# A state-space mixer on one core: the attention product with dt times x as weights on two column halves, turned back, and state products in plain 32 bits

## The chip, the core and the metric

The kernel runs on one core of one Trainium2 chip. The core has a matrix engine (TensorE, PE in the profile, with its weight loads as PEld), VectorE (DVE), ScalarE (ACT), GpSimd (POOL) and SyncE (SP, here for transfers alone). Each engine works through its own list in order, and the engines hand work to each other by semaphores. The metric is the device time of one execution in microseconds (us), the median of several runs.

## The reference, cut to what matters

Four sequences of 512 tokens are normalised, projected, sent through a short causal convolution, and then through a recurrence over 64 heads of 64 columns; groups of 8 heads share the matrices B and C (128 wide):

```
proj = einsum('bld,pd->blp', x, in_proj_w);  gate, hbc, dt = split(proj)
xBC = silu(conv(hbc));  x, B, C = split(xBC)
dt_p = softplus(dt + dt_bias);  dA = exp(dt_p * A);  dtx = dt_p * x
state = state * dA_t + dtx_t * B_t;  y_t = einsum('bhpn,bhn->bhp', state, C_t)      # per token
y = y + x * D;  yn = y * rsqrt(mean(y*y) + eps) * norm_weight * silu(gate)
out = einsum('bli,di->bld', yn, out_proj_w)
```

A second branch (four mixed streams with a Sinkhorn normalisation) gives a factor for the result. It lies in other parts of the kernel.

## The kernel before

The tokens go in two halves of 1024 (`mixer_block` runs twice), then `output_block` makes the output projection. A half has two sequences, and of each four chunks of 128 tokens: 8 chunks, numbered k = 0 to 7 so that the two sequences alternate. The outer loop is over 8 groups of 8 heads (512 columns).

A group has 20 slots, `s` = 0 to 19. In each slot TensorE projects one 128-column tile of weights against 512 tokens (`project`, 24 passes of fp32r data: high and low parts of both operands in three products for each of 8 steps). Slots 0 to 11 give x, B and C, which ScalarE and VectorE convolve; slots 12 to 19 give the gate. In the gate slots the recurrence runs chunk by chunk: slot 12+k starts chunk k (`start`: transposes of x and B, and the product of B and C) and multiplies chunk k-1 (`mult`). Chunk 7 is multiplied in slot 0 of the next group. In slots 0 to 7 of the next group the finished chunks are turned back to channels (`turn`).

For one chunk the work is: VectorE makes `attn` for 8 heads as differences of running sums (`diffs`, L706, eight instructions), ScalarE takes the exponent (`exps`, L511), VectorE multiplies by the masked B-C product (L719). `dtx` is dt times x (L715); the Pool makes `dtx_dec` from it (L351). TensorE's `mult` then makes three things: the attention product into `bank_y` (L947: for each head the weights are `attn` of 128x128, and 64 columns of `dtx` move), the product of C and the state into `bank_inter` (L951 to L953) for k from 2, and the chunk's addition to the state into `bank_state` (L956 to L958) for k to 5. The last two are split: ScalarE rounds each operand to a high part (`c_hi`, `st_hi`, `b_hi`, `dec_hi`), the Pool subtracts for the low parts (`c_lo`, `st_lo`, `b_lo`, `dec_lo`), and TensorE adds three products. L956 waits for `dec_lo`. VectorE's `after_mult` adds it up (`y`, `state`), ScalarE squares and scales (`square`, `scale_y`), the Pool makes the inverse root (`norm`).

The order is written out by hand. In a gate slot TensorE does `project(s)`, `mult(k-1)`, `start(k)`. VectorE does `diffs(k)`, the gate's silu, `after_mult(k-1)`, `after_start(k)`, and in even slots the low part of the next weight tile (`w_lo`, L662). ScalarE does the gate tile's tanh and copy (L498, L499, which wait for the slot's projection), `exps(k)`, in even slots the high part of the next weight tile (`w_hi`, L461), then the rounding, `square`, the copy of B, and `scale_y`. The Pool does the low parts of C and state, `norm(k-1)`, `dtx_dec`, and the low parts of B and `dtx_dec`.

Of the kernel before, what the change touches and what calls it, by code (L numbers as in the profile page):

```python
# [17 lines left out]
F32 = mybir.dt.float32  # L18
# [121 lines left out]
def mixer_block(nc, core, mix, half):  # L140
# [3 lines left out]
    with ExitStack() as ctx:  # L144
# [19 lines left out]
        b_hi, b_lo = sb("b_hi", [P, P], F32R), sb("b_lo", [P, P], F32R)  # L164
        dec_hi, dec_lo = sb("dec_hi", [P, GC], F32R), sb("dec_lo", [P, GC], F32R)
# [5 lines left out]
        c_hi, c_lo = sb("c_hi", [P, P], F32R), sb("c_lo", [P, P], F32R)  # L171
        st_hi, st_lo = sb("st_hi", [P, GC], F32R), sb("st_lo", [P, GC], F32R)
        y = sb("y", [P, GC])
        ssq = sb("ssq", [P, 2])
# [57 lines left out]
        started, multiplied, y_turned = sem("started"), sem("multiplied"), sem("y_turned")  # L232
        inter_step, y_done, state_step, state_done = sem("inter_step"), sem("y_done"), sem("state_step"), sem("state_done")
        squared, nvar_done, rstd_done, yn_done = sem("squared"), sem("nvar_done"), sem("nrstd_done"), sem("yn_done")
        gated = sem("gated")
        inter_hi, inter_lo = sem("inter_hi"), sem("inter_lo")
        dec_high, dec_low = sem("dec_high"), sem("dec_low")
# [108 lines left out]
        def _(pool):  # L346
            def decayed(g, k):

                pool.wait_ge(dtx_done, NT * g + k + 1)
                need(pool, dec_low, MOVES * g + k)  # L350
                pool.tensor_tensor(heads(dtx_dec[:, :]), heads(dtx[:, k % 2, :]),  # L351
                                   per_head(mix.decay, k, g), ALU.mult).then_inc(dec_done, 1)

            def decayed_low(g, k):
                pool.wait_ge(b_copied, MOVES * g + k + 1)
                pool.tensor_tensor(b_lo[:, :], b_tok[:, :], b_hi[:, :].bitcast(F32), ALU.subtract)
                pool.wait_ge(dec_high, MOVES * g + k + 1)
                pool.tensor_tensor(dec_lo[:, :], dtx_dec[:, :], dec_hi[:, :].bitcast(F32),
                                   ALU.subtract).then_inc(dec_low, 1)

            def inter_low(g, k):

                pool.wait_ge(inter_hi, (NT - SEQS) * g + k - SEQS + 1)
                toks = slice(chunk_tile(k) * P, (chunk_tile(k) + 1) * P)
                pool.tensor_tensor(c_lo[:, :], xbc[:, XT + 1, toks], c_hi[:, :].bitcast(F32), ALU.subtract)
                pool.tensor_tensor(st_lo[:, :], state[:, k % 2, :], st_hi[:, :].bitcast(F32),
                                   ALU.subtract).then_inc(inter_lo, 1)
# [59 lines left out]
            def step(g, first, last):  # L427
                if first:
                    for t in range(NT):
                        mix_streams(t)  # L430
                    pool.wait_ge(cum_stored, 16)
                for s in range(SLOTS):
                    before, mult, _ = tail_of(g, s, first)
                    if mult is not None:
                        norm(before, mult)
                    if START <= s:
                        k = s - START
                        if k >= SEQS:
                            inter_low(g, k)
                        if k:  # L440
                            norm(g, k - 1)
                        if k < MOVES:
                            decayed(g, k)
                            decayed_low(g, k)
# [11 lines left out]
        def _(act):  # L456
# [56 lines left out]
            def b_tokens(g, k):  # L513
                act.wait_ge(bc_done, NT * g + k + 1)
                need(act, multiplied, NT * g + k)
                need(act, dec_low, MOVES * g + k)
                act.activation(b_tok[:, :], bank_bg[:, 0:P], ACT.Copy)
                act.activation(b_hi[:, :], bank_bg[:, 0:P], ACT.Copy).then_inc(b_copied, 1)

            def decayed_high(g, k):  # L520
                act.wait_ge(dec_done, MOVES * g + k + 1)
                need(act, multiplied, NT * g + k)
                act.activation(dec_hi[:, :], dtx_dec[:, :], ACT.Copy).then_inc(dec_high, 1)
# [6 lines left out]

            def inter_high(g, k):

                act.wait_ge(multiplied, NT * g + k)
                act.wait_ge(state_done, MOVES * g + k - SEQS + 1)
                toks = slice(chunk_tile(k) * P, (chunk_tile(k) + 1) * P)
                act.activation(c_hi[:, :], xbc[:, XT + 1, toks], ACT.Copy)
                act.activation(st_hi[:, :], state[:, k % 2, :], ACT.Copy).then_inc(inter_hi, 1)
# [56 lines left out]
            def step(g, first, last):  # L594
                for s in range(SLOTS):
                    before, mult, _ = tail_of(g, s, first)
                    if first:
                        early(s)
                    if s < START:
                        split_next_hi(g, s, last)  # L600
                    if s < CONV_SLOTS:
                        tap(g, s)
                        if s:
                            tanh(g, s - 1)
                    else:
# [12 lines left out]
                    if START <= s:  # L618
                        k = s - START
                        exps(g, k)  # L620
                        split_next_hi(g, s, last)
                        if k < NT - 2:
                            load_cum(g, k + 2)
                        if k >= SEQS:
# [7 lines left out]
                        if k < MOVES:  # L632
                            decayed_high(g, k)
# [18 lines left out]
            groups(act, step)  # L652
            square(GROUPS - 1, NT - 1)
# [4 lines left out]
        def _(dve):  # L658
# [66 lines left out]
            def after_mult(g, k):  # L725
# [15 lines left out]
                dve.wait_ge(inter_step, at + 1)  # L741
                dve.tensor_tensor(yk, yk, bank_y[:, :], ALU.add).then_inc(inter_step, 1)
# [162 lines left out]
        def _(pe):  # L905
# [34 lines left out]
            def mult(g, k):  # L940
                t = chunk_tile(k)
                pe.wait_ge(attn_done, NT * g + k + 1)
# [3 lines left out]
                for h in range(HPG):  # L946
                    mm = pe.matmul(bank_y[:, h * HD:(h + 1) * HD], attn[:, k % 2, h, :],  # L947
                                   dtx[:, k % 2, h * HD:(h + 1) * HD], start=True, stop=True)
                if k >= SEQS:
                    pe.wait_ge(inter_lo, (NT - SEQS) * g + k - SEQS + 1)  # L950
                    pe.matmul(bank_inter[:, :], c_hi[:, :], st_hi[:, :], start=True, stop=False)  # L951
                    pe.matmul(bank_inter[:, :], c_hi[:, :], st_lo[:, :], start=False, stop=False)
                    mm = pe.matmul(bank_inter[:, :], c_lo[:, :], st_hi[:, :], start=False, stop=True)  # L953
                if k < MOVES:
                    pe.wait_ge(dec_low, MOVES * g + k + 1)
                    pe.matmul(bank_state[:, :], b_hi[:, :], dec_hi[:, :], start=True, stop=False)  # L956
                    pe.matmul(bank_state[:, :], b_hi[:, :], dec_lo[:, :], start=False, stop=False)
                    mm = pe.matmul(bank_state[:, :], b_lo[:, :], dec_hi[:, :], start=False, stop=True)  # L958
                mm.then_inc(multiplied, 1)

# [87 lines left out]
            def step(g, first, last):  # L1048
                for s in range(SLOTS):
# [16 lines left out]
                    if turn_k is not None:  # L1066
                        turn(before, turn_k)
                    if START <= s:
# [3 lines left out]
                        start(g, k)  # L1072

            front()
            groups(pe, step)
            for k in range(NT):
                if k == DRAIN:
                    mult(GROUPS - 1, NT - 1)
                turn(GROUPS - 1, k, True)
# [429 lines left out]
```

## Time and profile before

| what | value |
|---|---|
| three runs | 3214.03 to 3216.81 us, median 3215.78 us |
| profiled execution, first to last instruction | 3213.0 us |
| mixer blocks, first to last attention product | 128.6 to 2461.2 us |
| TensorE busy | 3077.2 us, 96% |
| VectorE busy | 2594.7 us, 81% |
| ScalarE busy | 1327.1 us, 41% |
| GpSimd busy | 859.8 us, 27% |
| granted TensorE clock, mean | 0.986 of full |

A timeline row gives the start in us, the duration in us (of a merged row from the first start to the last end), engine, line, operation, out<-in, shapes and the number of instructions merged; in brackets stands idle time of the engine before it and what ended it. A TensorE pass outlasts its issue: the next one starts before it ends. A plain 32-bit product stands as two instructions.

### The profile page before, as it was taken

The page shows a single profiled execution, that of the slowest core. Times are in us where ns is not written, and L with a number is a line of the kernel's source. Part 1 is how long each engine was busy: PE and PEld are TensorE (multiplying, and loading weights), DVE is VectorE, ACT ScalarE, POOL GpSimd, SP SyncE. Part 2 cuts the span into 40 slices and gives each one's busy share as a digit, 9 for nine tenths or more (in the row PEclk, how much of TensorE's full clock was granted, in tenths as well). Part 3 has the DMA queues.
Part 4 walks back from the last instruction along what each step waited for, and adds up shares of the span by engine and source line. Part 5 has one row for each costly group of instructions (what it writes and reads, how often), then busy time and mean ns, then how long its engine had stood idle before and what let it go on. Part 6 is the DMA issues. An engine that isn't in the chain of part 4 may idle for free. (4 is left out here: it accounts for less than half of the span.)

```text
span 3213.0 us, 48127 instructions
## 1 busy us (share of the span) xinstructions
PE 3077.2 (96%) x15240; PEld 2569.4 (80%) x15240; DVE 2594.7 (81%) x4252; ACT 1327.1 (41%) x2274; POOL 859.8 (27%) x899
## 2 busy tenths in 40 slices
PE   8999999999999997999999999999997999999998
PEld 6888888888888886888888887888886788887786
DVE  7888797979788887897878878797977887668777
ACT  3444343534444443453444435353533323233443
POOL 3423140504232242441322314050513000001112
PEclk9999999999999998999999999999998999999999
DMA  3322212231322213323222221213122343456564
GB/s 134 111 82 84 79 66 85 66 98 59 100 68 88 82 63 121 118 66 95 66 93 79 79 85 65 85 66 93 64 92 83 136 146 139 147 179 220 203 215 174
DMA packets 168072, 335.17 MB, mean 104 GB/s; under 512 B 14192, under 2 KB 84976, under 8 KB 167920
## 3 DMA queue, kind: packets, MB, share of 16 engines
q1 hardware_dynamic: 140880, 246.95, 24.1%
q10 hardware_dynamic: 22944, 71.84, 6.3%
q0 software_dynamic: 4096, 14.68, 1.2%
q8 instruction: 56, 0.92, 0.1%
q14 instruction: 96, 0.79, 0.1%
HBM read 288.85 MB, written 44.56 MB: 104 GB/s over the span
## 5 line engine op out<-in xcount | busy, mean ns | idle before, releaser
L919 PE MATMUL bank<-x_hi,w_hi 128*128 128x512 f32 x2560 | 1026.8, 401 | 0.5 <-DVE acc L680 0.5
L921 PE MATMUL bank<-x_hi,w_lo 128*128 128x512 f32 x2560 | 1000.4, 391 | 0.0
L920 PE MATMUL bank<-x_lo,w_hi 128*128 128x512 f32 x2560 | 997.6, 390 | 0.0
L680 DVE SCALAR_TENSOR_TENSOR acc<-bank,conv_w,acc 128x511 f32<-128x511 f32 (+2 forms) x576 | 431.1, 748 | 315.4 <-ACT acc L477 287.9
L921 PEld LDWEIGHTS bank<-x_hi,w_lo 128*128 128x128 f32 x2560 | 481.0, 188 | 104.3
L920 PEld LDWEIGHTS bank<-x_lo,w_hi 128*128 128x128 f32 x2560 | 482.9, 189 | 92.8
L919 PEld LDWEIGHTS bank<-x_hi,w_hi 128*128 128x128 f32 x2560 | 482.8, 189 | 92.1 <-issue 1.3
L1428 PE MATMUL bank<-wo_hi,y_hi 128*128 128x512 f32 x1024 | 401.8, 392 | 26.3 <-DVE wo_lo L1295 23.0
L1429 PE MATMUL bank<-wo_lo,y_hi 128*128 128x512 f32 x1024 | 399.9, 391 | 0.0
L1430 PE MATMUL bank<-wo_hi,y_lo 128*128 128x512 f32 x1024 | 399.7, 390 | 0.0
L477 ACT ACTIVATE acc<-bank,tap_par 128x512 f32<-128x512 f32 x192 | 149.1, 776 | 597.3 <-PE bank L921 575.3
L351 POOL TENSOR_TENSOR dtx_dec<-dtx,decay 128x512 f32<-128x512 f32 x96 | 138.5, 1443 | 958.6 <-DVE dtx L715 958.6
L706 DVE TENSOR_SCALAR attn<-cum_b,cum 128x128 f32<-128x128 f32 x1024 | 378.3, 439 | 0.0
L1239 ACT ACTIVATE y_hi<-y_raw 128x1024 fp32r<-128x1024 f32 x128 | 135.7, 1060 | 398.6 <-PE bank L1430 283.0
L1294 DVE TENSOR_TENSOR y_lo<-y_raw,y_hi 128x1024 fp32r<-128x1024 f32 x128 | 169.6, 1325 | 153.4 <-ACT wo_hi L1240 153.0
L947 PEld LDWEIGHTS bank<-dtx,attn 128*128 128x128 f32 x2048 | 248.5, 192 | 17.4 <-DVE attn L719 7.8
L1428 PEld LDWEIGHTS bank<-wo_hi,y_hi 128*128 128x128 f32 x1024 | 193.1, 189 | 72.9 <-DVE wo_lo L1295 28.6
L947 PE MATMUL bank<-dtx,attn 128*128 128x64 f32 x2048 | 243.2, 272 | 7.0 <-DVE attn L719 7.0
L662 DVE TENSOR_TENSOR w_lo<-w_raw,w_hi 128x1024 fp32r<-128x1024 f32 x160 | 210.0, 1312 | 46.0 <-ACT w_hi L461 46.0
L1430 PEld LDWEIGHTS bank<-wo_hi,y_lo 128*128 128x128 f32 x1024 | 193.1, 189 | 40.5
L1429 PEld LDWEIGHTS bank<-wo_lo,y_hi 128*128 128x128 f32 x1024 | 193.2, 189 | 39.6
L541 ACT ACTIVATE yn<-y,nrstd 128x512 f32<-128x512 f32 x128 | 92.5, 723 | 231.5 <-POOL nrstd L376 231.5
(180 smaller groups left out, 4351.7 us busy)
## 6 DMA issues: line engine op xcount, KB each, us to landing
w_raw<-in_w_in SPq DMA_DIRECT2D x160, 512.0 KB, 3.6
cum_b<-cum_scratch ACTq DMA_DIRECT2D x128, 512.0 KB, 3.7
y_raw<-y_scratch SPq DMA_DIRECT2D x128, 512.0 KB, 3.3
y_scratch<-gate SPq DMA_DIRECT2D x128, 256.0 KB, 2.4
wo_raw<-in_w_out SPq DMA_DIRECT2D x128, 256.0 KB, 3.5
xbc<-in_x SPq DMA_DIRECT2D x16, 512.0 KB, 4.0
yn<-in_x SPq DMA_DIRECT2D x16, 512.0 KB, 3.6
o_sb<-in_x POOLq DMA_DIRECT2D x16, 512.0 KB, 6.5
```

Source lines behind the costliest of these rows:

```text
L477: act.activation(acc[:, s % 2, :], bank_proj[s % 2][:, :], ACT.Identity, bias=tap_par[:, m, 1:2], scale=tap_par[:, m, 0:1]).then_inc(tap_d ...
L662: dve.tensor_tensor(w_lo[m % 2][:, :, :], w_raw[:, m % 2, :, :], w_hi[m % 2][:, :, :].bitcast(F32), ALU.subtract).then_inc(w_split, 1)
L680: dve.scalar_tensor_tensor(acc[:, s % 2, back:], bank_proj[s % 2][:, 0:SEQ - back], mix.conv_w[:, g, m, 3 - back:4 - back], acc[:, s % 2, ...
L706: op = dve.tensor_scalar(attn[:, k % 2, h, :], cum_b[:, k % 2, h, :], mix.cum[:, chunk_tile(k), bass.ds(g * HPG + h, 1)], 0.0, ALU.subtrac ...
L919: pe.matmul(out, w_hi[m % 2][:, k, :], hi, start=(k == 0), stop=False)
L920: pe.matmul(out, w_hi[m % 2][:, k, :], lo, start=False, stop=False)
L921: mm = pe.matmul(out, w_lo[m % 2][:, k, :], hi, start=False, stop=(k == KT - 1))
L947: mm = pe.matmul(bank_y[:, h * HD:(h + 1) * HD], attn[:, k % 2, h, :], dtx[:, k % 2, h * HD:(h + 1) * HD], start=True, stop=True)
L1294: dve.tensor_tensor(y_lo[j][:, :], y_raw[:, j, :], y_hi[j][:, :].bitcast(F32), ALU.subtract)
L1428: pe.matmul(bank[t][:, :], y_hi[j][:, toks], w_hi[j][:, :], start=first, stop=False)
L1429: pe.matmul(bank[t][:, :], y_hi[j][:, toks], w_lo[j][:, :], start=False, stop=False)
L1430: mm = pe.matmul(bank[t][:, :], y_lo[j][:, toks], w_hi[j][:, :], start=False, stop=last)
```

## The change

The attention product exchanges its operands: the weights are now the 64 columns of `dtx` of a head, and `attn` (128 columns) moves. The result is y transposed, 64 channels by 128 tokens; even heads go to the lower, odd heads to the upper 64 partitions of `bank_y`, that is to the two column halves of the array. ScalarE copies it to `y_t` (`keep_y`), and TensorE turns it back into `bank_y` with four transposes (`back`), for which VectorE now waits (`y_back`). The products with the state, and those that add to it, take the 32-bit operands as they are, one plain product in place of three split ones, and all high and low parts of these operands go, on ScalarE and on the Pool.

```diff
@@ POOL, decayed and what follows
-                need(pool, dec_low, MOVES * g + k)
+                need(pool, multiplied, NT * g + k)
...
-            def decayed_low(g, k):          # b_lo, dec_lo
-            def inter_low(g, k):            # c_lo, st_lo
...
@@ ACT
-                act.activation(b_tok[:, :], bank_bg[:, 0:P], ACT.Copy)
-                act.activation(b_hi[:, :], bank_bg[:, 0:P], ACT.Copy).then_inc(b_copied, 1)
-            def decayed_high(g, k):         # dec_hi
-            def inter_high(g, k):           # c_hi, st_hi
+                act.activation(b_tok[:, :], bank_bg[:, 0:P], ACT.Copy).then_inc(b_copied, 1)
+            def keep_y(g, k):
+                act.wait_ge(y_made, NT * g + k + 1)
+                need(act, y_back, NT * g + k)
+                act.activation(y_t[:, :], bank_y[:, :], ACT.Copy).then_inc(y_kept, 1)
...
                     if mult is not None:
+                        keep_y(before, mult)
                         square(before, mult)
...
-                        if k >= SEQS:
-                            inter_high(g, k)
                         if k:
+                            keep_y(g, k - 1)
                             square(g, k - 1)
@@ DVE, after_mult
                 if k < SEQS:
+                    dve.tensor_copy(state[:, k % 2, :], bank_state[:, :]).then_inc(state_done, 1)
                     dve.wait_ge(dx_done, NT * g + k + 1)
+                    dve.wait_ge(y_back, NT * g + k + 1)
                     dve.tensor_tensor(yk, bank_y[:, :], dx[:, :], ALU.add).then_inc(y_done, 1)
-                    dve.tensor_copy(state[:, k % 2, :], bank_state[:, :]).then_inc(state_done, 1)
                     return
...
                 dve.wait_ge(inter_step, at + 1)
+                dve.wait_ge(y_back, NT * g + k + 1)
                 dve.tensor_tensor(yk, yk, bank_y[:, :], ALU.add).then_inc(inter_step, 1)
@@ PE, mult
-                    mm = pe.matmul(bank_y[:, h * HD:(h + 1) * HD], attn[:, k % 2, h, :],
-                                   dtx[:, k % 2, h * HD:(h + 1) * HD], start=True, stop=True)
+                    rows, cols = slice((h % 2) * HD, (h % 2 + 1) * HD), slice((h // 2) * P, (h // 2 + 1) * P)
+                    mm = pe.matmul(bank_y[rows, cols], dtx[:, k % 2, h * HD:(h + 1) * HD],
+                                   attn[:, k % 2, h, :], start=True, stop=True)
+                mm.then_inc(y_made, 1)
                 if k >= SEQS:
-                    pe.wait_ge(inter_lo, (NT - SEQS) * g + k - SEQS + 1)
...
+                    pe.wait_ge(state_done, MOVES * g + k - SEQS + 1)
+                    mm = pe.matmul(bank_inter[:, :], xbc[:, XT + 1, toks], state[:, k % 2, :], start=True, stop=True)
                 if k < MOVES:
-                    pe.wait_ge(dec_low, MOVES * g + k + 1)
...
+                    pe.wait_ge(b_copied, MOVES * g + k + 1)
+                    pe.wait_ge(dec_done, MOVES * g + k + 1)
+                    mm = pe.matmul(bank_state[:, :], b_tok[:, :], dtx_dec[:, :], start=True, stop=True)
                 mm.then_inc(multiplied, 1)
+            def back(g, k):
+                pe.wait_ge(y_kept, NT * g + k + 1)
+                for c in range(XT):
+                    mm = pe.transpose(bank_y[:, c * P:(c + 1) * P], y_t[:, c * P:(c + 1) * P], core.ident[:, :])
+                mm.then_inc(y_back, 1)
@@ PE, step
                     if turn_k is not None:
                         turn(before, turn_k)
+                    if mult_k is not None:
+                        back(before, mult_k)
...
                         start(g, k)
+                        if k:
+                            back(g, k - 1)
```

On TensorE, in the gate slot that multiplies chunk 2 and starts chunk 3, the rows between two projections stood so (`bank` is any accumulator, a count x8 is one product for each head):

```order
L947 MATMUL bank<-dtx,attn 128x64 x8
L951 MATMUL bank<-st_hi,c_hi 128x512
L952 MATMUL bank<-st_lo,c_hi 128x512
L953 MATMUL bank<-st_hi,c_lo 128x512
L956 MATMUL bank<-dec_hi,b_hi 128x512
L957 MATMUL bank<-dec_lo,b_hi 128x512
L958 MATMUL bank<-dec_hi,b_lo 128x512
L935 MATMUL bank<-ident,xbc 128x128 x4
L936 MATMUL bank<-ident,xbc 128x128
L937 MATMUL bank<-xbc 128x128
```

and stand so in the changed kernel (its line numbers):

```order
L918 MATMUL bank<-attn,dtx 64x128 x8
L923 MATMUL bank<-state,xbc 128x512
L927 MATMUL bank<-dtx_dec,b_tok 128x512
L904 MATMUL bank<-ident,xbc 128x128 x4
L905 MATMUL bank<-ident,xbc 128x128
L906 MATMUL bank<-xbc 128x128
L934 MATMUL bank<-ident,y_t 128x128 x4
```

Six split passes have become two plain products, and the four transposes of `back` (L934) stand last, between the start of chunk 3 and the next projection.

On ScalarE, in the even slot 14 (chunk 2 starts, chunk 1 is multiplied), the rows were:

```order
L498 ACTIVATE th<-bank 128x512
L499 ACTIVATE gate<-bank,norm_w 128x512
L511 ACTIVATE attn<-attn 128x1024
L461 ACTIVATE w_hi_0<-w_raw 128x1024
L505 DMA cum_b<-cum_scratch 128x1024
L536 ACTIVATE c_hi<-xbc 128x128
L537 ACTIVATE st_hi<-state 128x512
L528 ACTIVATE yn,ssq<-y 128x512
L517 ACTIVATE b_tok<-bank 128x128
L518 ACTIVATE b_hi<-bank 128x128
L541 ACTIVATE yn<-y,nrstd 128x512
L523 ACTIVATE dec_hi<-dtx_dec 128x512
```

and are:

```order
L476 ACTIVATE th<-bank 128x512
L477 ACTIVATE gate<-bank,norm_w 128x512
L489 ACTIVATE attn<-attn 128x1024
L439 ACTIVATE w_hi_0<-w_raw 128x1024
L483 DMA cum_b<-cum_scratch 128x1024
L499 ACTIVATE y_t<-bank 128x512
L504 ACTIVATE yn,ssq<-y 128x512
L494 ACTIVATE b_tok<-bank 128x128
L509 ACTIVATE yn<-y,nrstd 128x512
```

The new copy to `y_t` (L499) stands where the rounding of C and state stood, behind the exponent and the weight split; four roundings are gone.

## Rows read from the trace of the kernel before

**Rows 1.** The page's busy table: busy us, share of the span, instructions.
```profile
PE 3077.2 (96%) x15240; PEld 2569.4 (80%) x15240; DVE 2594.7 (81%) x4252; ACT 1327.1 (41%) x2274; POOL 859.8 (27%) x899
```

**Rows 2.** Waits of TensorE: us in total, times, longest us.
```profile
PE bank L956 <- POOL dec_lo L358: 52.8, 57, 1.5
```

**Rows 3.** Timeline of TensorE: starts of attention products and of `turn`, one group.
```profile
715.43 1.89 PE L947 MATMUL bank<-dtx,attn 128*128 128x64 f32 x16
...
732.87 1.89 PE L947 MATMUL bank<-dtx,attn 128*128 128x64 f32 x16
...
775.40 1.89 PE L947 MATMUL bank<-dtx,attn 128*128 128x64 f32 x16
...
784.11 1.89 PE L947 MATMUL bank<-dtx,attn 128*128 128x64 f32 x16
...
786.59 0.60 PE L969 MATMUL bank<-ident,yn 128*128 128x128 f32 x4
...
792.50 0.60 PE L969 MATMUL bank<-ident,yn 128*128 128x128 f32 x4
```

**Rows 4.** Timeline of TensorE: one middle slot from its attention product on.
```profile
743.51 1.89 PE L947 MATMUL bank<-dtx,attn 128*128 128x64 f32 x16
745.22 0.48 PE L951 MATMUL bank<-st_hi,c_hi 128*128 128x512 f32 x1
...
746.67 0.49 PE L956 MATMUL bank<-dec_hi,b_hi 128*128 128x512 f32 x1 [0.51 <-POOL dec_lo L358]
...
747.46 0.60 PE L935 MATMUL bank<-ident,xbc 128*128 128x128 f32 x4
...
748.15 0.47 PE L919 MATMUL bank<-x_hi,w_hi 128*128 128x512 f32 x1
```

**Rows 5.** Timeline of VectorE in the middle slots, and differences beside an idle Pool.
```profile
741.68 1.21 DVE L719 TENSOR_TENSOR attn<-attn,bc 128x1024 f32<-128x1024 f32 x1
...
743.41 3.67 DVE L706 TENSOR_SCALAR attn<-cum_b,cum 128x128 f32<-128x128 f32 x8
...
748.96 0.68 DVE L742 TENSOR_TENSOR y<-y,bank 128x512 f32<-128x512 f32 x1
...
751.66 1.52 DVE L719 TENSOR_TENSOR attn<-attn,bc 128x1024 f32<-128x1024 f32 x1
...
753.70 1.21 DVE L662 TENSOR_TENSOR w_lo<-w_raw,w_hi 128x1024 fp32r<-128x1024 f32 x1
...
776.52 1.65 DVE L706 TENSOR_SCALAR attn<-cum_b,cum 128x128 f32<-128x128 f32 x8
```

**Rows 6.** Timeline of the Pool beside them.
```profile
743.53 1.05 POOL L351 TENSOR_TENSOR dtx_dec<-dtx,decay 128x512 f32<-128x512 f32 x1
...
745.33 1.29 POOL L358 TENSOR_TENSOR dec_lo<-dtx_dec,dec_hi 128x512 fp32r<-128x512 f32 x1 [0.33 <-ACT dec_hi L523]
...
780.06 0.47 POOL L365 TENSOR_TENSOR c_lo<-xbc,c_hi 128x128 fp32r<-128x128 f32 x1 [4.52 <-ACT st_hi L537]
```

**Rows 7.** Timeline of TensorE: plain 32-bit products before the groups.
```profile
67.18 1.02 PE L1018 MATMUL bank<-attn,causal 128*128 128x512 f32 x2
68.04 1.02 PE L1020 MATMUL bank<-attn,dx 128*128 128x512 f32 x2
```

**Rows 8.** Timeline of ScalarE in the middle slots.
```profile
734.95 0.58 ACT L498 ACTIVATE th<-bank 128x512 f32<-128x512 f32 x1
...
735.99 1.06 ACT L511 ACTIVATE attn<-attn 128x1024 f32<-128x1024 f32 x1
...
747.12 1.06 ACT L511 ACTIVATE attn<-attn 128x1024 f32<-128x1024 f32 x1 [0.81 <-DVE attn L706]
...
748.09 1.04 ACT L461 ACTIVATE w_hi<-w_raw 128x1024 fp32r<-128x1024 f32 x1
...
749.24 0.62 ACT L537 ACTIVATE st_hi<-state 128x512 fp32r<-128x512 f32 x1
```

More of the change, by code:

```diff
@@ L162, in mixer_block @@
         b_tok = sb("b_tok", [P, P])
-        b_hi, b_lo = sb("b_hi", [P, P], F32R), sb("b_lo", [P, P], F32R)
-        dec_hi, dec_lo = sb("dec_hi", [P, GC], F32R), sb("dec_lo", [P, GC], F32R)
         dtx = sb("dtx", [P, 2, GC])
@@ L169, in mixer_block @@
         state = sb("state", [P, SEQS, GC])
-        c_hi, c_lo = sb("c_hi", [P, P], F32R), sb("c_lo", [P, P], F32R)
-        st_hi, st_lo = sb("st_hi", [P, GC], F32R), sb("st_lo", [P, GC], F32R)
         y = sb("y", [P, GC])
+        y_t = sb("y_t", [P, GC])
         ssq = sb("ssq", [P, 2])
@@ L232, in mixer_block @@
         started, multiplied, y_turned = sem("started"), sem("multiplied"), sem("y_turned")
+        y_made, y_kept, y_back = sem("y_made"), sem("y_kept"), sem("y_back")
         inter_step, y_done, state_step, state_done = sem("inter_step"), sem("y_done"), sem("state_step"), sem("state_done")
@@ L235, in mixer_block @@
         gated = sem("gated")
-        inter_hi, inter_lo = sem("inter_hi"), sem("inter_lo")
-        dec_high, dec_low = sem("dec_high"), sem("dec_low")
         stored = [sem("stored0"), sem("stored1")]
@@ L349, in decayed @@
                 pool.wait_ge(dtx_done, NT * g + k + 1)
-                need(pool, dec_low, MOVES * g + k)
+                need(pool, multiplied, NT * g + k)
                 pool.tensor_tensor(heads(dtx_dec[:, :]), heads(dtx[:, k % 2, :]),
                                    per_head(mix.decay, k, g), ALU.mult).then_inc(dec_done, 1)
-            def decayed_low(g, k):
[L355 to L359, printed above, removed]
-            def inter_low(g, k):
[L363 to L367, printed above, removed]
             def norm(g, k):
@@ L437, in step @@
                         k = s - START
-                        if k >= SEQS:
-                            inter_low(g, k)
                         if k:
@@ L443, in step @@
                             decayed(g, k)
-                            decayed_low(g, k)
             pool.memset(eps[:, :], NORM_EPS).then_inc(constants, 1)
@@ L515, in b_tokens @@
                 need(act, multiplied, NT * g + k)
-                need(act, dec_low, MOVES * g + k)
-                act.activation(b_tok[:, :], bank_bg[:, 0:P], ACT.Copy)
-                act.activation(b_hi[:, :], bank_bg[:, 0:P], ACT.Copy).then_inc(b_copied, 1)
-            def decayed_high(g, k):
-                act.wait_ge(dec_done, MOVES * g + k + 1)
-                need(act, multiplied, NT * g + k)
-                act.activation(dec_hi[:, :], dtx_dec[:, :], ACT.Copy).then_inc(dec_high, 1)
+                act.activation(b_tok[:, :], bank_bg[:, 0:P], ACT.Copy).then_inc(b_copied, 1)
[3 more added lines that the diff above has]
+                act.activation(y_t[:, :], bank_y[:, :], ACT.Copy).then_inc(y_kept, 1)
             def square(g, k):
@@ L529, in square @@
                                accum_out=ssq[:, k % 2:k % 2 + 1]).then_inc(squared, 1)
-            def inter_high(g, k):
[L533 to L537, printed above, removed]
             def scale_y(g, k):
@@ L631, in step @@
                             scale_y(g, k - 1)
-                        if k < MOVES:
-                            decayed_high(g, k)
             for t in range(NT):
@@ L652, in _ @@
             groups(act, step)
+            keep_y(GROUPS - 1, NT - 1)
             square(GROUPS - 1, NT - 1)
@@ L941, in mult @@
                 t = chunk_tile(k)
+                toks = slice(t * P, (t + 1) * P)
                 pe.wait_ge(attn_done, NT * g + k + 1)
@@ L946, in mult @@
                 for h in range(HPG):
-                    mm = pe.matmul(bank_y[:, h * HD:(h + 1) * HD], attn[:, k % 2, h, :],
-                                   dtx[:, k % 2, h * HD:(h + 1) * HD], start=True, stop=True)
+                    rows, cols = slice((h % 2) * HD, (h % 2 + 1) * HD), slice((h // 2) * P, (h // 2 + 1) * P)
+                    mm = pe.matmul(bank_y[rows, cols], dtx[:, k % 2, h * HD:(h + 1) * HD],
+                                   attn[:, k % 2, h, :], start=True, stop=True)
+                mm.then_inc(y_made, 1)
                 if k >= SEQS:
-                    pe.wait_ge(inter_lo, (NT - SEQS) * g + k - SEQS + 1)
-                    pe.matmul(bank_inter[:, :], c_hi[:, :], st_hi[:, :], start=True, stop=False)
-                    pe.matmul(bank_inter[:, :], c_hi[:, :], st_lo[:, :], start=False, stop=False)
-                    mm = pe.matmul(bank_inter[:, :], c_lo[:, :], st_hi[:, :], start=False, stop=True)
+                    pe.wait_ge(state_done, MOVES * g + k - SEQS + 1)
+                    mm = pe.matmul(bank_inter[:, :], xbc[:, XT + 1, toks], state[:, k % 2, :], start=True, stop=True)
                 if k < MOVES:
-                    pe.wait_ge(dec_low, MOVES * g + k + 1)
-                    pe.matmul(bank_state[:, :], b_hi[:, :], dec_hi[:, :], start=True, stop=False)
-                    pe.matmul(bank_state[:, :], b_hi[:, :], dec_lo[:, :], start=False, stop=False)
-                    mm = pe.matmul(bank_state[:, :], b_lo[:, :], dec_hi[:, :], start=False, stop=True)
+                    pe.wait_ge(b_copied, MOVES * g + k + 1)
+                    pe.wait_ge(dec_done, MOVES * g + k + 1)
+                    mm = pe.matmul(bank_state[:, :], b_tok[:, :], dtx_dec[:, :], start=True, stop=True)
                 mm.then_inc(multiplied, 1)
+            def back(g, k):
[3 more added lines that the diff above has]
+                mm.then_inc(y_back, 1)
             def turn(g, k, drain=False):
@@ L1078, in _ @@
                     mult(GROUPS - 1, NT - 1)
+                    back(GROUPS - 1, NT - 1)
                 turn(GROUPS - 1, k, True)
```

1 line of the change is left out of this document (removed).

## The prediction

> **What bounds the kernel now.** Three views, in this order. The busy table [rows 1]: TensorE is 96% busy, VectorE 81%. The waits of TensorE [rows 2]: in the mixer its one repeated wait is L956, for the Pool's `dec_lo`, 52.8 us in 57 waits. Then the timeline of one group's chunk slots, since shares say nothing of one stage. I call T(k) the start of the attention product (L947) in slot k, the slot that projects gate tile slot 12+k and multiplies chunk k-1. In the group at 709 us [rows 3] the first two such slots (k=1, 2) take 732.87-715.43 = 17.44 us, the four in the middle (k=3 to 6) 775.40-732.87 = 42.53, or 10.63 each, k=7 takes 8.71, and from the last product (chunk 7, in the next group's slot 0) to the second turn 792.50-784.11 = 8.39. Together 77.07 us; this stretch comes 16 times (2 halves of 8 groups). All that the change can move lies in it: the conv slots and the output block keep their instructions.
>
> In the middle slots TensorE is not alone. In [rows 4] the products take 743.51 to 746.67 and the L956 start waits; in [rows 5] VectorE goes from attn (741.68) to the differences (743.41) with no gap, and the eight differences take 3.67 us beside a busy Pool, where they take 1.65 us beside an idle one (776.52; the Pool's next work starts at 780.06). The reason stands in [rows 5, 6]: `dtx_dec` holds the Pool from 743.53 to 744.58 and `dec_lo` to 746.62, and VectorE's operations on SBUF alone stand still meanwhile. So the slot of 10.6 us is a loop over VectorE, Pool, ScalarE and TensorE, and taking TensorE work out of it shortens it only as far as the next loop lets it.
>
> **TensorE's own work, part by part.** Plain 32-bit product: a 128x512 one is two passes, and L1018 to L1020 is 68.04-67.18 = 0.86 us [rows 7], 0.43 a pass. A split product takes 0.77 now: in [rows 3] attention and inter products together last 786.59-784.11 = 2.48, and the attention part is 745.22-743.51 = 1.71 [rows 4]. So each of the 192 state and inter products costs 0.09 us more, 17 us of TensorE time.
> Attention product: 16 passes (8 heads, two each) of 64 moving columns take those 1.71 us, 0.107 a pass. Afterwards the moving operand has 128 columns: a quarter of 0.43 is again 0.107. If the two column halves run beside each other, the second pass of a head lies beside the first of the next, and 16 passes take the time of 9: A = 0.96 us. If they don't, A = 1.71. No row shows a half-array product, so both ends stand; I take 0.96, since the two heads share neither weights, columns nor output partitions. Going over to the half array and back costs between nothing and 0.16 us each time, the part of a pass that outlasts its issue (1.02 less two passes of 0.43 [rows 7]); I take nothing, as the change from split to plain products at 743.51 shows no gap in TensorE's row [rows 4], and keep the other end as a rival.
> Transposes back: four like L935's, 0.60 with their tail [rows 4], so 0.44 of issue; new on TensorE in each of 128 multiplications, 56 us.
> The wait for `dec_lo` goes: the Pool's chain loses `b_lo`, `dec_lo` and ScalarE's `dec_hi` between, over 2 us, and `dtx_dec` is made while the next projection runs.
> On TensorE alone this is -128*0.75 (attention, -96), +17, +56, -53, so -76 us. If that were the path the time would be 3140. I think it is not.
>
> **The new wait.** `back` needs `y_kept`, made by ScalarE's `keep_y`. On ScalarE `keep_y(k-1)` stands behind the gate tile's tanh and copy, behind `exps(k)` and, in even slots, behind the weight split. And `exps(k)` waits for VectorE's differences of chunk k, which stand behind everything that VectorE does for the chunk before. Queued behind `back` on TensorE is the whole next projection (5.46 us); behind VectorE's wait for `y_back` stand y, dtx, attn and the next differences. This closes a loop. Its length, from rows:
> four transposes with their tail 0.60 [rows 4]; from VectorE's y+bank (748.96) to attn (751.66) 2.70; attn to the differences 743.41-741.68 = 1.73; the differences 1.65 plus some 0.80 in which `dtx_dec` (1.05, less what VectorE overlaps) holds them, 2.45 [rows 5, 6]; exps to the next 0.97 (747.12 to 748.09); the copy 0.62 (like `st_hi`) [rows 8]; three hand-overs, 0.23 (the difference to exps one is 0.04; the others I estimate at 0.1 from the same rows). Sum 9.30. An even slot adds the weight split on ScalarE, 1.04 less the 0.09 by which the next one starts early (as exps does), 0.95: **10.25**. An odd slot adds VectorE's `w_lo`, which stands between the two slots, 1.21 less 0.07, 1.14: **10.44**. In slot 7 no `dtx_dec` is made: 9.64.
>
> There is a second floor, from T on ScalarE: the projection's tail to T+0.2 (0.16 [rows 7] and a hand-over), tanh and gate copy 1.04 (734.95 to 735.99), exps 0.97, in even slots 0.95, copy 0.62: `back` starts at T+2.9 or T+3.85 [rows 8]. `back` and the projection up to the next product are 792.50-786.59 = 5.91 [rows 3]. So no odd slot is under 8.8 us and no even one under 9.76. TensorE's own floor is A + 0.86 n + 0.69 (start, 748.15-747.46) + 5.91, with n = 1 or 2 products.
>
> **Sum, A = 0.96, slot by slot, the latest of the three floors.** k=1: 9.0 (ScalarE 8.8, the differences a little later); k=2: 9.76 (ScalarE; TensorE's own 8.4); k=3: 9.3 (TensorE); k=4: 10.25; k=5: 10.44; k=6: 10.25 (loop); k=7: 9.64 (loop); the next group's slot 0, where `turn` stands ahead of `back` and hides the copy: 0.96+0.86+0.44+5.91 = 8.17. Together 76.81 against 77.07: -0.26 us. The middle four gain 2.3 us, the edges (k=1, 2, 7) give 2.2 back, slot 0 gains 0.2. Times 16 this is -4 us. The profiled execution spans 3213.0, the median of the three runs is 3215.78; I take the sum off the median, as both hold the same 16 stretches: **3212 us**: no change that can be told. (About 0.2%, 6.4 us, is what a measurement of this kernel can tell from none.)
>
> **The rivals.**
> *Column halves don't overlap* (slower). A = 1.71 adds to the slots that TensorE bounds: k=1 9.2, k=3 10.1, slot 0 8.92; the loop slots stay. Sum 78.56, +1.5 a group, +24 us: 3240. For it: no row shows half-array products side by side. Against: the loads hide today, two 512-column passes with their loads take 0.86, which is the moving columns alone [rows 7]. It decides from A above about 1.3. The Trainium skill ("TensorE: Matmul & The Clock Gate", Part 3, The mechanism) says that a weight load overlaps running matmuls only when row groups differ, which is not so in [rows 7] on the full array; no run here shows halves.
> *Every going over drains TensorE in full.* Up to 2 times 0.16 in k=3 and slot 0 (elsewhere the wait absorbs it): +0.3 to +0.6 a group, 3217 to 3222, still no change. For it: the passes before and after the product use the full array. The Trainium skill ("TensorEngine Tiling (Array Packing)", Key Properties) states that a change of tiling mode drains the engine; no trace row here can show it.
> *TensorE is the path after all* (faster). If ScalarE gets to `keep_y` before TensorE reaches `back`, the -76 us come in whole or half: 3140 to 3178. Against: exps starts only at 747.12, 3.6 us after T = 743.51 [rows 4, 8], and TensorE would be at `back` at T+3.4.
> *The loop is shorter than I make it*, because `dtx_dec` falls behind the differences: 0.8 less in k=4 to 6: but k=4 and 6 stop at ScalarE's floor of 9.76, so 0.5+0.8+0.5, -1.8 a group: 3183. Against: the Pool's chain starts with y, at a fixed place in the loop.
> *TensorE's clock* falls in the new waits: by the floors above they are 0.6 to 1.4 us, below today's longest of 1.5 [rows 2], so I give it nothing.
>
> **How the numbers follow.** Forecast 0.40 (its own range 3203 to 3222, mostly within 0.2%, some of it below); no overlap 0.22; full drain 0.18; TensorE the path 0.06; shorter loop 0.10; other 0.04. Faster: 0.14 of the forecast, both fast rivals and 0.01, 0.31. Slower: the first rival, 0.03 of the forecast, 0.04 of the drain, 0.03 of the rest, 0.32. The same: 0.37. The range reaches to both sides until 2 in 10 are out: 3196 to 3242.
>
> **What would show it.** TensorE waits in `back` for ScalarE's `y_t`, 80 to 110 us in all, longest in k=2, 5 and 7; k=2 grows from 8.7 to 9.8 and k=7 from 8.7 to 9.6; the middle slots fall to 10.3; the differences take 1.7 to 2.5 us; 16 passes from 0.96 to 1.2 us. It is wrong if there is no wait before `back`, if k=3 is above 9.9 (no overlap), or if the clock falls in each group.

## The result and the profile after

The changed kernel takes 3205.03 us (median of 11 runs, 3198.69 to 3208.5) beside 3213.42 us for the kernel before in the same comparison. The ratio is 0.9971, 95% interval 0.9962 to 0.9980: faster by 0.29%. The profiled execution spans 3204.1 us, 8.9 less than before. 3212 us was forecast; the time lies in the forecast's own range, but just on the faster side of the 0.2% bound, to which that case gave 0.14.

The page's busy table after [rows 1 before]; columns are busy us, share of the span, instructions:

```profile
span 3204.1 us, 48155 instructions
PE 3085.1 (96%) x15560; PEld 2456.6 (77%) x15560; DVE 2445.9 (76%) x4252; ACT 1254.1 (39%) x2018; POOL 490.3 (15%) x515
```

The Pool lost 370 us of work and VectorE 149; TensorE's grew by 8. The waits of TensorE (us in total, times, longest) have this line where L956 stood [rows 2]:

```profile
PE bank L934 <- ACT y_t L499: 35.9, 76, 0.9
```

The wait for `dec_lo` is gone and the one for `y_t` has come. TensorE's timeline of the group at 709 us (L918 is the attention product, L923 and L927 the plain state products, L904 to L906 `start`, L934 `back`) [rows 3, 4]:

```profile
708.74 0.60 PE L904 MATMUL bank<-ident,xbc 128*128 128x128 f32 x4
...
715.09 1.09 PE L918 MATMUL bank<-attn,dtx 128*64 128x128 f32 x16
...
724.15 1.09 PE L918 MATMUL bank<-attn,dtx 128*64 128x128 f32 x16
...
726.69 0.39 PE L906 MATMUL bank<-xbc 128*128 128x128 f32 x2
727.87 0.66 PE L934 MATMUL bank<-ident,y_t 128*128 128x128 f32 x4 [0.80 <-ACT y_t L499]
...
733.95 1.09 PE L918 MATMUL bank<-attn,dtx 128*64 128x128 f32 x16
734.97 1.12 PE L923 MATMUL bank<-state,xbc 128*128 128x512 f32 x2
735.93 1.02 PE L927 MATMUL bank<-dtx_dec,b_tok 128*128 128x512 f32 x2
736.79 0.60 PE L904 MATMUL bank<-ident,xbc 128*128 128x128 f32 x4
737.23 0.27 PE L905 MATMUL bank<-ident,xbc 128*128 128x128 f32 x1
737.34 0.39 PE L906 MATMUL bank<-xbc 128*128 128x128 f32 x2
737.56 0.60 PE L934 MATMUL bank<-ident,y_t 128*128 128x128 f32 x4
...
743.57 1.09 PE L918 MATMUL bank<-attn,dtx 128*64 128x128 f32 x16
...
753.69 1.09 PE L918 MATMUL bank<-attn,dtx 128*64 128x128 f32 x16
```

From one L918 to the next is a slot. In slot k=2 (from 724.15) `back` begins 1.18 us after L906, in k=3 (from 733.95), which has no wait, 0.22 after it. Slot by slot, from the starts of L947 before and L918 after in this group:

| slot | before | forecast | after |
|---|---|---|---|
| k=1 | 8.71 | 9.0 | 9.06 |
| k=2 | 8.73 | 9.76 | 9.80 |
| k=3 | 10.64 | 9.3 | 9.62 |
| k=4 | 10.21 | 10.25 | 10.12 |
| k=5 | 11.20 | 10.44 | 10.32 |
| k=6 | 10.48 | 10.25 | 10.10 |
| k=7 | 8.71 | 9.64 | 9.67 |
| next slot 0, to the second turn | 8.39 | 8.17 | 8.34 |
| sum | 77.07 | 76.81 | 77.03 |

The shape is the forecast one: the middle slots give, the edges take, the group stays. ScalarE's timeline in slot k=5 shows the new chain [rows 8]:

```profile
753.80 0.60 ACT L476 ACTIVATE th<-bank 128x512 f32<-128x512 f32 x1
754.29 0.68 ACT L477 ACTIVATE gate<-bank,norm_w 128x512 f32<-128x512 f32 x1
756.33 1.06 ACT L489 ACTIVATE attn<-attn 128x1024 f32<-128x1024 f32 x1 [1.35 <-DVE attn L673]
...
757.30 0.58 ACT L499 ACTIVATE y_t<-bank 128x512 f32<-128x512 f32 x1
```

The attention product was over by 754.8, and the copy of its result stands behind an exponent that waits 1.35 us for VectorE. VectorE in the same slot [rows 5], and the Pool [rows 6]:

```profile
751.00 1.22 DVE L686 TENSOR_TENSOR attn<-attn,bc 128x1024 f32<-128x1024 f32 x1
752.13 0.68 DVE L688 TENSOR_TENSOR dx<-bank,d_all 128x512 f32<-128x512 f32 x1
752.73 1.21 DVE L629 TENSOR_TENSOR w_lo<-w_raw,w_hi 128x1024 fp32r<-128x1024 f32 x1
753.87 2.43 DVE L673 TENSOR_SCALAR attn<-cum_b,cum 128x128 f32<-128x128 f32 x8
...
758.69 0.69 DVE L711 TENSOR_TENSOR y<-y,bank 128x512 f32<-128x512 f32 x1 [0.57 <-PE bank L934]
```

```profile
752.86 1.99 POOL L347 TENSOR_TENSOR dtx_dec<-dtx,decay 128x512 f32<-128x512 f32 x1
```

The differences take 2.43 us (3.67 before), and VectorE then waits for `back`: the loop is closed.

**Where the 8.9 us are.** From the starts of the attention products over the whole span:

| stretch | before | after | difference |
|---|---|---|---|
| start to first product | 128.58 | 128.79 | +0.21 |
| seven full groups, first half | 1027.04 | 1026.30 | -0.74 |
| last group, first half, product 0 to 7 | 67.85 | 65.29 | -2.56 |
| to the first product of the second half | 140.04 | 139.07 | -0.97 |
| seven full groups, second half | 1027.94 | 1026.61 | -1.33 |
| last group, second half, product 0 to 7 | 67.78 | 65.30 | -2.48 |
| last product to the end | 753.8 | 752.7 | -1.0 |

Fourteen of the sixteen groups give 2 us together; the last groups of the two halves give 5, and the stretches behind them 2. The timeline of VectorE in the first half's last slot, before and then after:

```profile
1219.80 1.69 DVE L749 TENSOR_TENSOR y<-y,dx 128x512 f32<-128x512 f32 x1
...
1222.20 1.21 DVE L719 TENSOR_TENSOR attn<-attn,bc 128x1024 f32<-128x1024 f32 x1
```

```profile
1217.70 0.69 DVE L718 TENSOR_TENSOR y<-y,dx 128x512 f32<-128x512 f32 x1
...
1219.11 1.21 DVE L686 TENSOR_TENSOR attn<-attn,bc 128x1024 f32<-128x1024 f32 x1
```

and TensorE's last attention product of that half, before and after:

```profile
1223.47 2.29 PE L947 MATMUL bank<-dtx,attn 128*128 128x64 f32 x16 [3.51 <-DVE attn L719]
```

```profile
1220.38 1.09 PE L918 MATMUL bank<-attn,dtx 128*64 128x128 f32 x16 [2.63 <-DVE attn L686]
```

There the path runs through VectorE: `y` plus `dx` takes 0.69 in place of 1.69, and the product's wait falls by 0.9. The Pool's low parts caused the 1.69, as two of the kernels below show (VectorE of state_only, where they are gone and the attention product is as before, then of attn_only, which keeps them):

```profile
1197.22 0.69 DVE L706 TENSOR_TENSOR y<-y,dx 128x512 f32<-128x512 f32 x1
```

```profile
1279.72 1.49 DVE L763 TENSOR_TENSOR y<-y,dx 128x512 f32<-128x512 f32 x1
```

This last slot takes 6.97 us in state_only and 7.82 in attn_only; it was 7.80 before.

### The profile page after: what moved, and what is told of

It is laid out like the page before. It is cut to its first block and busy times, and to the rows that moved or that the text cites. A ratio compares the mean times of both kernels' runs of the same rounds, so it can differ in the third digit from the quotient of the medians.

```text
span 3204.1 us, 48155 instructions
## 1 busy us (share of the span) xinstructions
PE 3085.1 (96%) x15560; PEld 2456.6 (77%) x15560; DVE 2445.9 (76%) x4252; ACT 1254.1 (39%) x2018; POOL 490.3 (15%) x515
## 5 line engine op out<-in xcount | busy, mean ns | idle before, releaser
L673 DVE TENSOR_SCALAR attn<-cum_b,cum 128x128 f32<-128x128 f32 x1024 | 274.9, 338 | 0.0
L353 POOL TENSOR_TENSOR nvar<-ssq,eps 128x1 f32<-128x1 f32 x128 | 126.2, 986 | 915.3 <-ACT yn L504 915.3
L629 DVE TENSOR_TENSOR w_lo<-w_raw,w_hi 128x1024 fp32r<-128x1024 f32 x160 | 200.9, 1256 | 46.0 <-ACT w_hi L439 46.0
L504 ACT ACTIVATE yn<-y 128x512 f32<-128x512 f32 x128 | 81.0, 632 | 342.6 <-DVE y L718 291.6
```

The source lines that it names most:

```text
L629: dve.tensor_tensor(w_lo[m % 2][:, :, :], w_raw[:, m % 2, :, :], w_hi[m % 2][:, :, :].bitcast(F32), ALU.subtract).then_inc(w_split, 1)
L673: op = dve.tensor_scalar(attn[:, k % 2, h, :], cum_b[:, k % 2, h, :], mix.cum[:, chunk_tile(k), bass.ds(g * HPG + h, 1)], 0.0, ALU.subtrac ...
```

## The experiments

Two theories. **Mine:** the state half frees the loop, the attention half saves little on TensorE, and the late place of `keep_y` on ScalarE gives the gain back. **The rival:** the loop through VectorE and the Pool, or the half-column products, keep the kernel slow wherever the copy stands.

**One half of the change alone: state_only.** Plain state products, all split parts gone, attention as before.

```diff
-                    pe.matmul(bank_state[:, :], b_hi[:, :], dec_hi[:, :], start=True, stop=False)
...
+                    mm = pe.matmul(bank_state[:, :], b_tok[:, :], dtx_dec[:, :], start=True, stop=True)
-                            decayed_low(g, k)
-                            inter_low(g, k)
-                            inter_high(g, k)
-                            decayed_high(g, k)
```

> The state products plain as in the change, the attention product as before (weights attn, no copy to y_t, no transposes back, no wait for them). Theory (the change is two halves of opposite sign: plain state products free the Pool and with it VectorE's differences; the attention half only puts a new wait in the place of the old one): no loop over ScalarE is left, TensorE bounds every slot: two-product slots 1.71+1.72+0.69+5.56 = 9.7 us, one-product slots 8.8, slot 0 8.5, in all 73.7 us a group against 77.1 before; differences at 2.0 to 2.5 us; about 3154 us. Rival (the gain comes from the attention product on column halves, the plain products only cost 0.09 us each): slower than the kernel before by up to 17 us less the old wait, 3180 to 3230.

Measured: 3164.1 us, ratio 0.9846 (0.9826 to 0.9866). The group's slots are 8.90, 8.90, four of 9.75, 8.90 and 8.58. VectorE's timeline there:

```profile
731.69 2.44 DVE L663 TENSOR_SCALAR attn<-cum_b,cum 128x128 f32<-128x128 f32 x8
...
735.90 0.69 DVE L692 TENSOR_TENSOR y<-bank,exp_cum 128x512 f32<-128x512 f32 x1 [1.17 <-PE bank L913]
```

VectorE now waits for TensorE: the loop is off the path, though each plain product costs TensorE more than the split one. The rival's 3180 and more falls. The time is 10 us above the theory's 3154, as each slot is 0.05 to 0.1 longer than it has. The whole change, 41 us slower than this, gives back most of what its state half brings.

**The other half alone: attn_only.** Attention on column halves with the late copy; state products split as before. The transposed y is kept in the buffer of `dtx`; for this the copy also waits until the Pool has read `dtx`, for which ScalarE stands idle nowhere in this run.

```diff
+                act.activation(dtx[:, k % 2, :], bank_y[:, :], ACT.Copy).then_inc(y_kept, 1)
...
+                    mm = pe.matmul(bank_y[rows, cols], dtx[:, k % 2, h * HD:(h + 1) * HD],
+                                   attn[:, k % 2, h, :], start=True, stop=True)
```

> The attention product on column halves with copy and transposes back as in the change, the state products split as before (y transposed is kept in the buffer of dtx that is free by then, for room). Theory: the Pool's low parts go on holding VectorE's differences (3 to 3.7 us), these lie in the new loop to the copy, and the loop is 11.0 to 11.5 us in the middle slots; about 80.7 us a group, some 3270 us, slower than before. Rival (the attention half is where the gain is): TensorE has 0.75 us less and 0.44 us more in each of 128 multiplications, some 3173 us.

Measured: 3326.13 us, ratio 1.0347 (1.0330 to 1.0365), 56 us above what I expected. The waits of TensorE:

```profile
PE bank L981 <- ACT dtx L531: 106.5, 108, 1.3
PE bank L972 <- POOL dec_lo L359: 53.2, 78, 1.6
```

Both waits stand side by side. The sign was foreseen, the size not: slots k=4 to 6 take mostly 11.7 to 11.9 us where I had 11.0 to 11.5. The timelines say which chain sets them. From `back` at 938.12 the way goes over VectorE's y plus bank (938.88), its attn (941.85) and the differences (944.72, 3.67 us long), the exponent that has waited for these (948.42) and the copy (949.39) to the next `back` at 950.02, 11.90 us later. This is the prediction's loop with 3.67 for the differences in place of 2.45 and 2.97 from y to attn in place of 2.70: 11.74 in an even slot and 11.93 in an odd one, against 11.72 and 11.89 measured. The wait for `dec_lo` lies beside it. Why k=1 and 2 take 10.2 to 10.3 stays open.

**The copy moved: keep_early.** The changed kernel with `keep_y` ahead of `exps` and the weight split.

```diff
                         k = s - START
+                        if k:
+                            keep_y(g, k - 1)
                         exps(g, k)
                         split_next_hi(g, s, last)
...
                         if k:
-                            keep_y(g, k - 1)
                             square(g, k - 1)
```

> The changed kernel with the copy to y_t moved ahead of the exponent (and of the weight split) on ScalarE, nothing else. Theory (the wait before the transposes back is the place of the copy behind exponent and differences): the copy ends by T+2.0 us, before TensorE has started the chunk, the wait goes, two-product slots stand at 9.6, one-product slots at 8.8, slot 0 at 8.3: 73.2 us a group, some 3145 us. Rival (the middle slots are bound by VectorE's own work or by TensorE, and the wait only shows it): no change, 3200 to 3210; VectorE's wait for the transposes back would go and another one come.

Measured: 3145.9 us, ratio 0.9791 (0.9775 to 0.9807): the fastest kernel of the study. ScalarE, then TensorE, in one of its slots:

```profile
728.31 0.68 ACT L477 ACTIVATE gate<-bank,norm_w 128x512 f32<-128x512 f32 x1
728.88 0.60 ACT L499 ACTIVATE y_t<-bank 128x512 f32<-128x512 f32 x1
729.36 1.07 ACT L489 ACTIVATE attn<-attn 128x1024 f32<-128x1024 f32 x1
```

```profile
727.71 1.09 PE L919 MATMUL bank<-attn,dtx 128*64 128x128 f32 x16
...
731.10 0.39 PE L907 MATMUL bank<-xbc 128*128 128x128 f32 x2
731.32 0.60 PE L935 MATMUL bank<-ident,y_t 128*128 128x128 f32 x4
...
737.33 1.09 PE L919 MATMUL bank<-attn,dtx 128*64 128x128 f32 x16
```

The copy ends 1.84 us before `back`, `back` starts 0.22 after L907, and no line for `y_t` is left among the waits. All slots are TensorE's own, 8.76 with one state product and 9.62 with two. So the copy's place alone costs the change 59 us, about 3.9 in each group (its seven slots take 64.76 instead of 68.69).

**Between the two places: keep_mid.** `keep_y` behind `exps`, ahead of the weight split.

```diff
                         exps(g, k)
+                        if k:
+                            keep_y(g, k - 1)
                         split_next_hi(g, s, last)
...
-                            keep_y(g, k - 1)
```

> The changed kernel with the copy to y_t moved ahead of the weight split on ScalarE, but left behind the exponent. The weight split stands there in even slots alone. Theory (differences, exponent and weight split stand one after the other ahead of the copy): the even slots lose the 0.95 us of the split as far as TensorE's own floor allows: k=2 from 9.77 to 8.8, k=4 and 6 from 10.1 to 9.62; the odd slots k=5 and 7 stay at 10.3 and 9.5, since there the differences and the exponent alone make the wait; 2.0 us a group less, some 3173 us. Rival (the wait comes from how long the ScalarE is busy, not from the differences that the exponent waits for): odd slots fall as well, and the time comes to that of the kernel with the copy in front, 3146 us.

Measured: 3172.49 us, ratio 0.9871 (0.9854 to 0.9887). Its wait:

```profile
PE bank L935 <- ACT y_t L499: 15.4, 30, 0.9
```

The even slots fall to TensorE's own time, k=2 to 8.85 and k=4 and 6 to 9.62; the odd ones stay, k=5 at 10.32 and k=7 at 9.70, so the rival falls. The weight split ahead of the copy is worth 33 us, the exponent ahead of it 27. Both parts of the prediction's loop are there.

**The pairs apart: halves_apart.** The even heads first, then the odd ones, so that neighbouring products share a column half.

```diff
-                for h in range(HPG):
+                for h in (0, 2, 4, 6, 1, 3, 5, 7):
```

> The changed kernel with the heads of the attention product in the order 0, 2, 4, 6, 1, 3, 5, 7, so that neighbours lie in the same column half. Theory (two passes run beside each other only where neighbours lie in different halves): 16 passes take 1.6 to 1.75 us in place of 1.0; slots that TensorE bounds grow by 0.7 (k=1 9.4, k=3 10.3, slot 0 9.1), the loop slots hardly; 79 us a group, some 3235 us. Rival (which neighbours stand together does not matter, or the product lies under the wait everywhere): 16 passes at 1.0 us and 3205 us, or passes at 1.7 us and still 3205.

Measured: 3226.09 us, ratio 1.0035 (1.0023 to 1.0047), 21 above the changed kernel. TensorE's timeline:

```profile
739.56 1.58 PE L918 MATMUL bank<-attn,dtx 128*64 128x128 f32 x16
741.07 1.13 PE L923 MATMUL bank<-state,xbc 128*128 128x512 f32 x2
```

From the product to the next one it is 1.51 us, against 1.02 in the order of the change and 1.71 before. So the pairs do run side by side, and their order matters; but 1.51 lies between my 1.6 to 1.75 and full overlap. The starts of the single passes, which keep an even 0.11 us within a half, say why: the odd heads' passes begin at 740.05, while the even heads still have three to start (740.16, 740.27 and 740.37), so the two halves overlap in the middle. Of the slots, only k=1, k=3 and slot 0 grow (to 9.25, 10.1 and 8.82); those that wait keep their length, and the wait for `y_t` shrinks to 5.3 us in 17 waits.

**The attention half with an early copy: attn_early.** As attn_only, with `keep_y` ahead of `exps`.

```diff
+                        if k:
+                            keep_y(g, k - 1)
                         exps(g, k)
...
-                            keep_y(g, k - 1)
```

> The attention half of the change alone (state products split as before), with the copy to y_t ahead of the exponent, as in the kernel that lost the new wait. Theory (on TensorE the attention half exchanges 1.7 us for 1.0 of passes, 0.3 of going over and 0.44 of transposes, and is worth nothing; what bounds the middle slots is the loop over the Pool's low parts): middle slots stay at 10.3 to 10.8 us, one-product slots near 8.7; some 3200 to 3230 us, no clear change from the kernel before. Rival (the attention half is worth its 0.75 us a chunk once its wait is gone): 0.3 us less in each slot, some 3170 us.

Measured: 3217.0 us, ratio 1.0014 (1.0004 to 1.0024). Its wait of TensorE:

```profile
PE bank L972 <- POOL dec_lo L359: 75.7, 88, 1.7
```

With the old loop in place, the shorter attention product only makes the wait for `dec_lo` behind it longer: 52.8 us before, 75.7 now. Four of these kernels with the kernels before and after, in us:

| state products | attention before | halves, copy early | halves, copy late |
|---|---|---|---|
| split | 3213 | 3217 | 3326 |
| plain | 3164 | 3146 | 3205 (the change) |

The plain state products are worth 49 us with the attention product as before. The attention half is worth 18 with them and nothing without. The late copy costs 59 with them and 109 without.

## Why the prediction came out as it did

**Borne out.** *The new wait and its loop:* `back` waits for `y_t`, longest in k=2, 5 and 7; k=2, 4, 5, 6 and 7 fall within 0.15 us of their floors (k=4 to 6 just under); keep_mid and keep_early take the two causes away one by one. *The differences:* 2.43 us for 2.45 forecast. *Plain products:* 0.86 a product (735.93 to 736.79). *TensorE the path after all* did not happen for the reason given: `exps` ahead of the copy. Where the copy is early, TensorE is the path, at 3146 for the 3140 of that rival. That these are so close is luck, as two errors cancel. Half columns and the plain products behind them cost 0.26 more in each of 128 multiplications than the sum has (next step), 33 us. And the old wait was worth more than the 52.8 us of its row, which counts from the modelled end of the pass before: without it a middle slot would take 8.72 + 0.77 = 9.49, and the four take 42.53, by which I estimate 73 us. *Column halves don't overlap* fell: k=3 is 9.62, under the 9.9 set for it. The Trainium skill's rule named there ("TensorE: Matmul & The Clock Gate", Part 3, The mechanism) is not borne out by these rows: 16 passes with their loads, which stand with 0.14 us each in the trace, take 1.02 us, 1.71 before.

**Step that missed: going over to half columns, "I take nothing".** In k=3, which TensorE sets, the forecast fell short by 0.32, and in slot 0 by 0.17. The rows above give three pieces. `start` to the product, 6.35 us by the starts of L904 (708.74) and L918 (715.09), was 6.25 before, to the product at 715.43 [rows 3]: +0.10.

```profile
709.18 0.60 PE L935 MATMUL bank<-ident,xbc 128*128 128x128 f32 x4
```

The product to L923 is 1.02 where eight passes of 0.107 are 0.86: +0.16. L923 to L927 is 0.96, where L927 to L904 is 0.86: +0.10. Together 0.36 for each of 128 multiplications. Not all of it is the change of shape. In state_only, where the products stay on the full array, the product takes 1.73 (1.71 before) and the first plain product behind it 0.91, which is 0.07 of the 0.36:

```profile
732.11 1.89 PE L905 MATMUL bank<-dtx,attn 128*128 128x64 f32 x16
733.84 1.08 PE L909 MATMUL bank<-state,xbc 128*128 128x512 f32 x2
734.75 1.02 PE L913 MATMUL bank<-dtx_dec,b_tok 128*128 128x512 f32 x2
```

Some 0.29 are left for going over and back. I had nearly this number as a rival, 2 x 0.16 [rows 7], and set it to nothing because a change from split to plain products shows no gap; that row was no case of the kind. The rule of the Trainium skill cited beside it ("TensorEngine Tiling (Array Packing)", Key Properties: a change of tiling mode drains the engine) agrees with these rows in kind; they show what the change costs, not what the engine does in it. So k=3 and slot 0 went as in the rival of the full drain.

With 0.96 for A the forecast already had 0.10 of the 0.36, so 0.26 are missing in k=3. Another 0.08 come from joining two rows wrongly: 0.69 for the start ends where a projection follows, and to `back` it is 0.77 (736.79 to 737.56). TensorE's own floor was thus 0.34 too low, 8.42 and 9.28 for the 8.76 and 9.62 of keep_early. Two other sums are off by 0.07: ScalarE's terms make 2.83 and 3.78, not 2.9 and 3.85, and k=3 without overlap is 10.03, not 10.1.

**Step that missed by a little: A.** I counted nine passes, 0.96; the halves run fully beside each other. In the trace the 16 passes start in eight pairs, 0.01 us between the two of a pair and 0.11 from pair to pair (733.95 to 734.76), and the crossing on top makes 1.02.

**Step that missed: "all that the change can move lies in" the sixteen stretches.** The groups alone are within 2 us of before. The last groups of the halves, which the forecast treated like any group, give 5.0, and the stretches after each a further 2. In the last group no next weight is split, so k=6 takes 9.62 as in keep_early; no projection stands behind k=7, which falls from 7.80 to 6.93 where it grows by 0.8 to 1.1 in the full groups; and before, both last groups had a slot k=5 of 12.8 us (see the clock below). These 7 us, where the forecast had half a microsecond, are why the difference is -8.9 and not -4, and why the time lies just past 0.2%. The full groups missed the other way, -2 us where the forecast had -3.6, so part of the error is hidden by luck.

**Step mis-sized: the wait, 80 to 110 us.** Against keep_early, which has the same TensorE work without it, the wait costs 59 us; the view of waits shows 35.9, as it counts from the modelled end of the pass before (in k=2 it has 0.80, and `back` begins 0.96 later than it does without a wait; the trace models the ends of TensorE's passes). The loop was sized well, TensorE's own work was 0.34 a slot too small, and a wait is the difference of the two: 0.34 in the six slots that wait, in 16 groups, is 33 us, most of what is missing.

**The clock.** I gave it nothing. Before, in seven of the sixteen groups, slot k=5 took 12.7 to 12.8 us instead of 11.2. TensorE's granted clock stood at 0.50 there, 1.2 GHz in place of 2.4 (from 610.6 to 614.0 in the slot shown). It fell within 0.6 us of the end of the wait of 1.5 us for `dec_lo`. Every group had this wait; in the other nine the clock stayed. The windows view of such a slot before and then after (us, busy and instructions of each engine, granted clock, DMA share, GB/s):

```profile
604.00:618.00 14.00, 12.46 (x60) 10.40 (x59) 13.45 (x23) 6.38 (x15) 9.49 (x9) 0.88 0.24 75
```

```profile
604.00:618.00 14.00, 13.55 (x83) 10.16 (x83) 13.44 (x27) 6.24 (x14) 6.20 (x6) 1.00 0.23 75
```

No group of the changed kernel has such a slot; its longest wait for `y_t` is 0.9 us. It was worth little, as the slot after it was a microsecond shorter (9.4 for 10.5): such a group took at most 69.2 us from product 0 to 7 where its neighbours took 68.7, and in the second half 68.8 where they took 68.9. With five of them among the fourteen full groups this is some 1 us, and about as much again in the two last groups, where k=5 and 6 took 22.2 us together for the 21.7 of other groups.

## What to carry to other kernels

When a result has to leave TensorE's accumulators and come back, cost the place of the copy in its engine's list first: behind a weight split and an exponent that waits for another engine, a copy of 0.6 us cost 59 us, 27 of them by the exponent. A saving on the busiest engine counts only after every other loop of that stage has been given a floor: the same change to the attention product was worth nothing with the old loop and 18 us without it. Change the array's shape as few times as the products allow, and read the stages at the ends of a loop apart from those in its middle.

## What the hardware showed that was not expected

Products on the two column halves overlap in full when they alternate (16 passes in 1.02 us) and still in part when four heads of one half stand ahead of four of the other (1.51). One going over and back costs some 0.29 us, part of it in the passes after the last half-column product.

VectorE and the Pool hold each other in both directions. The same eight differences take 1.65 us beside an idle Pool [rows 5], 2.43 beside one `dtx_dec` and 3.67 beside the Pool's whole chain, and `dtx_dec` itself takes 1.99 us instead of 1.05 [rows 6] when it starts beside `w_lo`. The Trainium skill ("SBUF — State Buffer", Who interferes with whom) has the two share a pair of ports that one instruction holds to its end; these rows agree.
